# Order of first-hop parts and matrix chunks inside a group of the attention stage

**Trace summary.** The page is one execution under the profiler, slowest core; times in us unless marked ns, Lnnn a source line. Parts: engine busy times, 40 slices in busy tenths (PEclk is TensorE's granted clock), DMA queues, the critical chain, the costliest instruction groups (busy, mean ns, idle before and its releaser), DMA issues. The chain is left out here.

```text
span 6957.4 us, 166459 instructions
## 1 busy us (share of the span) xinstructions
PE 5647.7 (81%) x69177; PEld 4821.0 (69%) x69177; DVE 3556.4 (51%) x5258; ACT 2074.3 (30%) x3367; POOL 3667.1 (53%) x3662
## 2 busy tenths in 40 slices
PE   7999999997477777777775665788888877999998
PEld 6999989996243334433333644778788877999998
DVE  7999972112256656666664875344444454212111
ACT  4777761000054555555544761000000000000000
POOL 2111101002777777777776745777766764562661
PEclk9999999998688888888887997899899988999999
DMA  4444437885366665665666846777777775898897
GB/s 141 182 186 179 187 131 251 276 275 170 98 198 193 193 202 189 196 200 186 197 198 189 246 146 196 246 246 241 236 244 234 253 208 170 293 318 298 289 321 250
DMA packets 856787, 1504.99 MB, mean 216 GB/s; under 512 B 222184, under 2 KB 644380, under 8 KB 843420
## 3 DMA queue, kind: packets, MB, share of 16 engines
q1 hardware_dynamic: 473536, 1118.88, 47.1%
q10 hardware_dynamic: 270428, 258.80, 11.8%
q0 software_dynamic: 112288, 119.37, 6.9%
HBM read 1053.59 MB, written 443.10 MB: 215 GB/s over the span
## 5 line engine op out<-in xcount | busy, mean ns | idle before, releaser
L479 POOL DMA_INDIRECT gath<-tab_l,idx x1664 | 1570.2, 944 | 1004.0 <-issue 976.6
L1717 POOL DMA_INDIRECT gath<-tab_l,idx x1209 | 1143.4, 946 | 462.4 <-issue 360.1
L970 ACT CAST wide<-banks 128x784 uint16<-128x784 f32 x784 | 651.8, 859 | 226.8 <-PE banks L920 226.8
L1087 POOL DMA_INDIRECT feat<-tab_rows,feat x520 | 497.2, 956 | 385.6 <-issue 149.3
L934 PE MATMUL banks<-feat,wide 128*128 128x129 f16 x9604 | 670.7, 220 | 0.3 <-ACT wide L970 0.3
L2167 PE MATMUL banks<-wide 128*128 128x392 f16 x896 | 310.9, 378 | 440.1 <-DVE wide L2580 393.1
L1881 ACT CAST resid<-banks 128x392 f16<-128x392 f32 x896 | 419.8, 487 | 685.0 <-PE banks L2167 679.5
L934 PEld LDWEIGHTS banks<-feat,wide 128*128 128x128 fp8e4 x9604 | 606.3, 97 | 0.5 <-issue 0.5
L687 ACT ACTIVATE area<-area 128x448 f32<-128x448 f32 x56 | 32.3, 576 | 1779.1 <-DVE area L683 1748.0
L2591 DVE TENSOR_TENSOR area<-gath,banks 128x448 f32<-128x448 f32 (+1 forms) x256 | 139.0, 584 | 809.4 <-DMA gath<-tab_l,idx 805.1
L2205 PE MATMUL banks<-area,ones 128*64 128x448 f32 (+1 forms) x1040 | 403.7, 571 | 143.8 <-DVE area L2591 143.7
(11 more groups left out here) (372 smaller groups left out, 10637.5 us busy)
## 6 DMA issues: line engine op xcount, KB each, us to landing
gath<-counts SPq DMA_DIRECT2D x266, 784.0 KB
oneh<-counts SPq DMA_DIRECT2D x266, 784.0 KB
matrix<-resid SPq DMA_DIRECT2D x224, 784.0 KB
feat<-matrix SPq DMA_DIRECT2D x196, 896.0 KB
counts<-wide SPq DMA_DIRECT2D x98, 1568.0 KB, 5.2
gath<-counts ACTq DMA_DIRECT2D x98, 784.0 KB
area<-counts ACTq DMA_DIRECT2D x98, 784.0 KB
area<-edge_feat SPq DMA_DIRECT2D x128, 448.0 KB
```

The lines of the kernel that those rows point to most:

```text
L479: pool.indirect_dma_start(out=to[:, h, c, 0:H], out_offset=None, in_=table[:, :], in_offset=bass.IndirectOffsetOnAxis(ap=idx[:, slot, c:c ...
L970: S.copy(to.rearrange("p s (b d) -> p b s d", d=2), banks[:, 2 * (g % 2):2 * (g % 2) + 2, :].rearrange("p b (h n) -> p (b h) n", h=2) [:, ...
L1087: pool.indirect_dma_start(out=far_in[:, n % 2, c, :], out_offset=None, in_=tab_rows[k - 1][:, :], in_offset=bass.IndirectOffsetOnAxis(ap=f ...
L1717: pool.indirect_dma_start(out=near[:, h, c, 0:H], out_offset=None, in_=tab_l2[:, :], in_offset=bass.IndirectOffsetOnAxis(ap=idx[:, slot, c ...
```

**Timings so far.**

| | value |
|---|---|
| median of 3 runs | 6970.19 us |
| profiled execution, its own time | 6959.26 us |
| its span | 6957.4 us |
| TensorE busy, whole span | 5647.7 us (81%) |
| GpSimd busy, whole span | 3667.1 us (53%) |
| stretch 4258 to 5651 us (chunks and parts): TensorE busy | 1130.24 of 1393.00 us |
| the same stretch: granted clock, DMA share, rate | 0.91, 0.76, 243 GB/s |
| one gather on GpSimd (L1717), mean | 946 ns |

**Task.**

```python
h = feat @ weight + h_bias                      # third layer
out = segment_sum(h[src] * attention, dst)      # 212500 edges, 12500 nodes, 64 features
x = layernorm(x + out)
h = x                                           # fourth layer
for _ in range(3):
    h = segment_sum(norm[:, None] * h[src], dst)
```

**Modification.** TensorE takes a part, then a chunk, then a part, and so on, until both lists of the group are empty. VectorE's matching work (`part_added`, `tile_sums`) follows the same order, and now stands behind `place(q + 2)`; before, `tile_sums` stood ahead of it. The loops of ScalarE and SyncE that issue the loads are as before.

```diff
+        def items_at(q):
+            chunks, pieces = [("chunk", n) for n in chunks_at(q)], [("part", x) for x in parts_at(q)]
+            out = []
+            while chunks or pieces:
+                out += pieces[:1] + chunks[:1]
+                pieces, chunks = pieces[1:], chunks[1:]
+            return out
...
                 att_group(pe, q)
-                for n in chunks_at(q):
-                    matrix_product(pe, n)
-                for n, j in parts_at(q):
-                    part_product(pe, n, j, turned)
-                    issued += 1
+                for kind, x in items_at(q):
+                    if kind == "chunk":
+                        matrix_product(pe, x)
+                    else:
+                        part_product(pe, *x, turned)
+                        issued += 1
                 for n, st in steps_at(q):
                     steps_pe(pe, n, st, issued)
...
                 add(q)
-                for n in chunks_at(q):
-                    if n % CHUNKS == CHUNKS - 1:
-                        tile_sums(dve, n // CHUNKS)
                 if q + 2 < GA:
                     place(q + 2)
-                for n, j in parts_at(q):
-                    part_added(dve, NB * n + j)
+                for kind, x in items_at(q):
+                    if kind == "part":
+                        part_added(dve, NB * x[0] + x[1])
+                    elif x % CHUNKS == CHUNKS - 1:
+                        tile_sums(dve, x // CHUNKS)
```

**Predicted.** In the attention stage, TensorE's waits for third chunks and parts alternate as the bound with GpSimd's gathers, close behind. Half of GpSimd's 85.5 us, 43 us, less 3 us for late copies gives 40 us: 6930 us, range 6895 to 6962.

**Effect.** The kernel now needs 1.3% less time.

The kernel takes 6876.22 us (median of 4 runs, 6871.7 to 6882.82) where it took 6972.04 us (4 runs, 6963.52 to 6976.83): a ratio of 0.9865, 95% interval 0.9849 to 0.988, or 96 us less. The profiled execution took 6877.84 us, its span is 6876.0 us; against the profiled one of before, whose own time lay 13 us under the median, the traces have 81.4 us to explain. The first to last window of the attention stage took 1587.2 us (4253.6 to 5840.8) and now takes 1508.5 us (4260.3 to 5768.8), so 78.7 us of it lie in that stage.

The account below looks back on a forecast made before the run.

Parts of the forecast that it names:

- so I count half: 43 us: Attention stage: of the 85.5 us GpSimd loses to late TensorE buffer frees, half comes back, 43 us.
- the prediction's sum: Whole kernel: 43 us won back from GpSimd's waits, with 3 us taken for late copies, gives 40 us.
- Two thirds of the 180 us gone: Attention stage: two thirds of TensorE's 180 us of waits for third chunks and third parts disappear.
- The step on third parts: Attention stage: third part wanted after 6.2 us, before 2.9 us, so most of its wait of up to 5.9 us goes.
- after a part, a chunk and a part: Attention stage: third chunk now wanted about 7.5 us after the first, before 1.65 us; its load took 5.2 us.
- The slow matmuls: TensorE, attention stage: work after a wait runs slower; some 30 us of such slow matmuls go.
- The late tile copies: Groups without parts: copying a tile's sums behind the one-hots costs a few us, taken as 3 us.
- The rival: Attention stage: loads in flight together take longer, waits return at every item, late copies add 15 us: 6985 us; slower: 0.08.

**Why the prediction was right in its direction and wrong in its size.**

The prediction was a gain of 40 us, to 6930 us, with a range down to 6895; the kernel gained 96 us, at 6876.22 us. The main cause is the one it named. In each group of edges TensorE multiplies chunks of a stored matrix and parts of the first hop, each kind loaded into two buffers of its own. With parts and chunks alternating, TensorE waits less for these loads (200.0 us before, 145.8 us after, over the attention stage), it frees the gathered rows in time, and GpSimd, whose gathers pace the stage, hardly stands still any more. The stage went from 1587.2 to 1508.5 us, and GpSimd's waits for TensorE in it from 102.3 to 17.7 us.

**What failed: "so I count half: 43 us".** The prediction knew that GpSimd lost 85.5 us in 1100 us to TensorE, and let only half of that come back, because groups with norm steps would stay long and two buffers let GpSimd run one group ahead. All but 8.7 us came back. The groups with norm steps did stay long: apart from its waits for gathers, TensorE took 17.2 us on average in the 20 such groups that lie where chunks and parts meet, and 16.5 us after the change, where a group's gathers take 16.2 us. But in the other 47 groups it went from 17.0 to 14.9 us, so that it now catches up between the long ones. The kernel that alternates with the chunk first bears this out: there the groups with norm steps stayed at 17.2 us, the others took 14.3 us, and GpSimd's waits in the stage still fell from 102.3 to 15.9 us.

The gathers of a stage follow each other on one engine, so that its length is the gathers plus GpSimd's waits. Taking GpSimd's waits for TensorE off the stage leaves nearly the same number in every kernel with thirteen gathers, whatever its order:

| order in the group | stage, us | GpSimd waits for TensorE | difference | time, us |
|---|---|---|---|---|
| before | 1587.2 | 102.3 | 1484.9 | 6972.04 |
| before, VectorE's tile copies late | 1627.9 | 142.3 | 1485.6 | 7018.31 |
| all parts, then all chunks | 1532.5 | 39.9 | 1492.6 | 6912.1 |
| alternating, chunk first | 1506.1 | 15.9 | 1490.2 | 6882.95 |
| after: alternating, part first | 1508.5 | 17.7 | 1490.8 | 6876.22 |

So a microsecond less of GpSimd's waits was nearly a microsecond less of the stage. With the whole 85.5 us in place of half, the prediction's sum would have been some 82 us; the stage gave 78.7. The table's differences are an account of one engine's time, not a proof. That the gathers bind is shown by leaving three of thirteen out: that takes 85 us off the kernel after, and 67 us off the kernel before, where they bound in part.

**"Two thirds of the 180 us gone" was too much.** Over the whole stage the part waits fell from 114.1 to 66.4 us, but the chunk waits only from 85.9 to 79.4 us: 54 us gone, not 120. The step on third parts was right: before, all 20 third parts of the groups 14 to 80 waited, 94.2 us in all, and after the change one did, 0.9 us. Two things did that, and the prediction had only the first: the third part is wanted later, and its load lands in 4.7 us instead of 7.7 (medians). Three things stood against it.

- 60.0 us of the chunk waits lie in the first 14 groups, which have no parts to alternate with, and 57.9 us are still there.
- Six of the eight later groups with three chunks have only two parts. There the third chunk does not stand "after a part, a chunk and a part" but after one part and one chunk, 4.3 us after the end of the first, and its load takes longer: 7.6 us in place of 4.7 (medians of all eight). These six wait 20.7 us, where all eight waited 25.9 us before. In the two groups with three parts the third chunk stands where the prediction put it and does not wait.
- A wait that the kernel before did not have: in 17 groups that follow a group of three parts, the first part waits for a load of about 10 us, 40.3 us in all.

**What the sum left out.** The waits at the norm steps in groups 14 to 80 fell from 39.4 to 12.2 us: the last part is now mostly followed by a chunk, behind which VectorE's adds and ScalarE's copies finish. With the chunk first in each pair, the wait for those adds ahead of the transposes is back (16.5 us over the stage, 16.1 us before, 6.9 us after). As that kernel took 6882.95 us all the same, the gain did not hang on these waits.

**The slow matmuls were right.** The prediction expected "some 30 us" of matmuls that run slower behind a wait. Over the stage TensorE's busy time fell from 1284.3 to 1257.5 us for the same matmuls, 27 us, and the mean matmul of a part from 230 and 227 to 221 and 222 ns (one value for each of the two buffers); the granted clock of groups 14 to 80, a mean of full and half speed, rose from 0.92 to 0.95.

**The late tile copies were right only in this order.** The prediction allowed 3 us for moving the copies of a tile's sums behind VectorE's one-hots, and the waits for copies grew by that in all (5.9 to 8.9 us). In the first 14 groups, which it had in mind, they grew from 1.0 to 7.0 us, and that stretch by 4.7 us. In the old order the same move alone made the kernel 50 us slower, 7018.31 us, since the next tile's first chunk stood right behind the copy. Here the price of VectorE's order depended on TensorE's.

**The rival was half right.** The prediction's way to a slower kernel was that chunk and part loads, always in flight together, each take longer, so that waits come back at every item. Loads do slow each other: with half of each chunk's load left out of the kernel before, the load of a group's third part fell from 7.7 to 5.8 us (median). And waits did come back or stay, but at a few kinds of items only: the first parts and third chunks told above, and some second parts (5.0 us in all). With all parts ahead of all chunks the third part's load took 4.8 us and the chunks' waits rose to 100.5 us; that kernel took 6912.1 us. So alternating gave the last 36 us, and some 56 us can be had by another order as well.

Of the 96 us, the two traces place 78.7 in the stage; their whole difference is 81.4 us, as the profiled execution of before lay 13 us under its median. The other 14 us are the distance of the two profiled executions from their medians, and no line is named for them.

**What to carry to other kernels.**

Find the engine whose work in a stage is serial and fixed, here thirteen gathers a group, and read how long it waits for the others: that wait is what a better order elsewhere can give back, and here nearly all of it came back once TensorE's mean time for a group lay under that of the gathers. Spread the uses of double-buffered loads of two kinds instead of taking them in blocks, and count, group by group, where there is something to alternate with. Look at the load times again in the new order, as they change with it. When another engine's order has to follow, price the move in the new order, not in the old one.

**What was not expected of the hardware.**

Two streams of loads, 784 and 896 KB each and issued by two engines, slow each other, and the order of their uses decides which one pays. From issue to landing in the traces, medians over the 20 third parts and 8 third chunks of groups 14 to 80, with TensorE's waits for them in all:

| order in the group | third part: load, waits, us | third chunk: load, waits, us |
|---|---|---|
| before: chunks, then parts | 7.7, 94.2 | 4.7, 25.9 |
| before, with half of each chunk's load | 5.8, 65.2 | 3.4, 15.4 |
| all parts, then all chunks | 4.8, 47.6 | 7.1, 44.5 |
| alternating, chunk first | 4.9, 16.8 | 5.5, none |
| after: alternating, part first | 4.7, 0.9 | 7.6, 20.7 |

In blocks, the kind that stands first lands in under 5 us and the other takes over 7 us. That the chunk loads are what slows the parts is shown by the halved ones; the opposite, parts slowing chunks, is read from the orders alone. All the same the total went up: from 4500 to 5580 us the DMA engines moved 243 GB/s before and 260 GB/s after.
